# Head experts: summing all heads' experts by a 0/1 product on 32-column tiles, with one output projection a block, and up products on their head's 64 rows

## The diff under test

One sum over the experts, one projection, half-height up products.

The output projection no longer contracts over experts. The gated results of all four pairs of heads are kept (the last two pairs in `gated_late`), and once a block, 8 products with a 0/1 matrix `fold` sum the experts, each pair of heads on its own 32-column tile of the PSUM tile; VectorE copies the sum to SBUF, and 4 products with Wo (128 x 128) give the output. The last pair of heads is added on VectorE instead of GpSimd. Each up product contracts over its head's 64 rows in place of all 128, of which 64 carried zero weights. The units at which preparation, choice, sum and output stand are moved.

```diff
-    PREPARE = {2: ("turn", 0), 3: ("project", 0), 6: ("logit", 0), 26: ("turn_gate", 0), 28: ("turn_gate", 1)}
+    PREPARE = {1: ("turn", 0), 5: ("project", 0), 9: ("logit", 0), 29: ("turn_gate", 0), 30: ("turn_gate", 1)}
-    EXP_AT = 6
+    EXP_AT = 12
-    CHOOSE_AT = {9: (0, 1, 2), 10: (3,), 13: (4,), 14: (5,), 17: (6, 7, 8), 18: (9,), 21: (10, 11, 12),
-                 22: (13,), 23: (14,), 24: (15,)}
+    CHOOSE_AT = {13: (0, 1), 15: (2, 3), 16: (4,), 17: (5, 6), 19: (7, 8), 20: (9,), 21: (10, 11), 23: (12, 13),
+                 24: (14,), 25: (15,)}
-    OUT_AT = timetable((8 * hp + 15 + (0, 1, 4, 5)[n], (hp, n)) for hp in range(HP) for n in range(4))
-    X_AT = 13
-    HEADS_AT = 4
+    SUM_AT, SUMMED_AT, OUT_AT, X_AT = 6, 8, 10, 12
+    HEADS_AT = 7
...
-                m = T.matmul(ps_u[u % 2][:, s, :], w_up_r[:, s, pair, :], up_in[:, parity, hp, :],
+                rows = slice(64 * s, 64 * s + 64)
+                m = T.matmul(ps_u[u % 2][:, s, :], w_up_r[rows, s, pair, :], up_in[rows, parity, hp, :],
                              start=True, stop=True)
...
-        def out(k, hp, n):
-
-            if n == 0:
-                pe.wait_ge(s_gated, HP * k + hp + 1)
-                if hp == 0:
-                    wait(pe, s_dve_x, k)
-                if hp == 0 and k == 0:
-                    pe.wait_ge(before.s_fin_read, before.fins)
-            s, second = divmod(n, 2)
-            for i in (2 * second, 2 * second + 1):
-
-                m = T.matmul(ps_o[:, i, :], gated[:, hp % 2, s, i * P:(i + 1) * P], wo[:, hp * 2 + s, :],
-                             start=(hp == 0 and s == 0 and i == 0), stop=(hp == HP - 1 and s == 1),
-                             skip_group_check=True)
-            if n == 3:
-                m.then_inc(s_wo, 1)
+        def sum_experts(k):
+
+            pe.wait_ge(s_gated, HP * (k + 1))
+            wait(pe, s_dve_x, k)
+            if k == 0:
+                pe.wait_ge(before.s_fin_read, before.fins)
+            for s in range(2):
+                for hp in range(HP):
+                    m = T.matmul(ps_sum[32 * hp:32 * hp + 32, :], fold[:, s, :], gated_of(hp)[:, s, :],
+                                 start=(s == 0), stop=(s == 1))
+            m.then_inc(s_sum, 1)
+
+        def out(k):
+
+            pe.wait_ge(s_summed, k + 1)
+            for i in range(BT):
+                m = T.matmul(ps_o[:, i, :], summed[:, i * P:(i + 1) * P], wo[:], start=True, stop=True)
+            m.then_inc(s_wo, 1)
...
-        add_groups(0, 0)
-        add_groups(0, 1)
-        add_groups(0, 2)
+        for hp in range(HP - 1):
+            add_groups(0, hp)
         with pool.Fori(1, BLOCKS) as k:
-            add_groups(k - 1, HP - 1)
             add_groups(k, 0)
...
+            if v == QUADS - 1:
+                dve.wait_ge(s_read, QUADS * (k + 1))
+                last = gated_of(HP - 1)
+                V.tensor_tensor(last, last, gated1[:], ALU.add).then_inc(s_gated, 1)
+
+        def take_sum(k):
+            dve.wait_ge(s_sum, k + 1)
+            V.tensor_copy(summed[:], ps_sum).then_inc(s_summed, 1)
...
-    a["L1_ffn_wo"] = c(np.tile(get("L1_ffn_Wo").reshape(H1, HD1, D).transpose(1, 0, 2), (8, 1, 1)))
+    a["L1_ffn_wo"] = c(get("L1_ffn_Wo"))
+    fold = blank((8, HD1, 2, 2, HD1), f)
+    for s in range(2):
+        fold[:, :, s, s] = np.eye(HD1, dtype=f)
+    a["L1_ffn_fold"] = fold.reshape(P, 2, 32)
```

More of the change, by code:

```diff
@@ L1265, in head_experts @@
     gated1 = over("ctx_t", "gated1", [P, 2, BLOCK])
-    wo = over("ctx_t", "wo", [P, H1, D])
+    summed = over("ctx_t", "summed", [P, BLOCK])
+    wo = over("ctx_t", "wo", [P, D])
+    fold = over("ctx_t", "fold", [P, 2, 32])
     emb = over("ctx_t", "emb", [P, P])
@@ L1269, in head_experts @@
     w_up = over("k_t", "w_up", [P, 2, PAIRS, P])
+    gated_late = nc.alloc_sbuf_tensor_at("D_gated_late", [P, 2, 2, BLOCK], F32, offset=before.home["k_t"])
     xt = over("k_t", "xt", [P, BLOCK])
@@ L1302, in head_experts, with gated_of @@
     ps_o = before.ps_o[:].rearrange("p a (i d) -> p (a i) d", d=D)
+    ps_sum = before.ps_o[:].rearrange("p a q -> p (a q)")
+    def gated_of(hp):
+        return (gated, gated_late)[hp // 2][:, hp % 2]
     s_w_first = sem("s_w_first")
@@ L1320, in head_experts @@
     s_gate = [sem(f"s_gate{i}") for i in range(GRING)]
+    s_sum = sem("s_sum")
+    s_summed = sem("s_summed")
     s_wo = sem("s_wo")
@@ L1356, in load @@
             sp.dma_start(to[:], io["L1_ffn_" + name]).then_inc(s_w_first, 16)
-        for to, name in ((b_up, "b_up"), (b_down, "b_down"), (wo, "wo")):
+        for to, name in ((b_up, "b_up"), (b_down, "b_down"), (wo, "wo"), (fold, "fold")):
             sp.dma_start(to[:], io["L1_ffn_" + name]).then_inc(s_w, 16)
@@ L1409, in move @@
         sp.wait_ge(s_out, 16 * BLOCKS)
-    W_FIRST, W_ALL = 16 * 5, 16 * 6
+    W_FIRST, W_ALL = 16 * 5, 16 * 7
     ORDERED = [PREPARE[u] for u in sorted(PREPARE)]
@@ L1484, in experts @@
                     job(k + 1, jobs_before(k) + n, kind, arg)
[L1485 to L1491, removed]
+                if u in DOWN_AT:
+                    what, of_before = DOWN_AT[u]
+                    if not of_before:
+                        down(k, *what)
+                    elif not first:
+                        down(k - 1, *what)
+                if u == SUM_AT and not first:
+                    sum_experts(k - 1)
+                if u == OUT_AT and not first:
+                    out(k - 1)
                 if first:
@@ L1509, in all_blocks @@
                 down(BLOCKS - 1, QUADS - 1, s)
-            for hp, n in (what for what, of_before in OUT_AT.values() if of_before):
-                out(BLOCKS - 1, hp, n)
+            sum_experts(BLOCKS - 1)
+            out(BLOCKS - 1)
         return OnTensor(prepare, ready, up, all_blocks)
@@ L1537, in add_groups @@
             pool.wait_ge(s_read, QUADS * k + EG * (hp + 1))
-            to = gated[:, hp % 2]
+            to = gated_of(hp)
             G.tensor_tensor(to, to, gated1[:], ALU.add).then_inc(s_gated, 1)
@@ L1554, in on_gpsimd @@
                 add_groups(k, hp)
-        add_groups(BLOCKS - 1, HP - 1)
         add_bias(BLOCKS - 1)
@@ L1642, in gating @@
             if v % EG == 0:
-                wait(dve, s_wo, HP * k + v // EG - 1)
-                to = gated[:, v // EG % 2]
+                if v == 0:
+                    wait(dve, s_sum, k)
+                to = gated_of(v // EG)
             else:
@@ L1649, in gating @@
                                    ALU.add, ALU.mult).then_inc(s_read, 1)
+            if v == QUADS - 1:
[5 more added lines that the diff above has]
+            V.tensor_copy(summed[:], ps_sum).then_inc(s_summed, 1)
         def add_to_stream(k):
-            dve.wait_ge(s_wo, HP * (k + 1))
+            dve.wait_ge(s_wo, k + 1)
             to = x_sb[:, bass.ds(BT * k, BT), :]
@@ L1665, in experts @@
                 if u == HEADS_AT and not last:
-                    split_heads(k + 1, jobs_before(k) + at[3][0])
+                    split_heads(k + 1, jobs_before(k) + at[5][0])
                 if u in GATING_AT:
@@ L1675, in experts @@
                         choose(k + 1, step)
+                if u == SUMMED_AT and not first:
+                    take_sum(k - 1)
                 if u == X_AT and not first:
@@ L1698, in all_blocks @@
             gating(BLOCKS - 1, 1, QUADS - 1)
+            take_sum(BLOCKS - 1)
             add_to_stream(BLOCKS - 1)
```

## The program it belongs to

```python
def _L1_ffn_ref(x, Wm, bm, expert_emb, W1, b1, W2, b2, Wo, bo):
    BS, L, D = (4, 256, 128)
    H, E, K = (8, 16, 2)
    HD = D // H
    bs, L_, d = x.shape
    h = x @ Wm + bm
    t = h.reshape(bs * L_ * H, HD)
    logits = t @ expert_emb
    w = jax.nn.softmax(logits, axis=-1)
    topw, topi = jax.lax.top_k(w, K)
    hmid = jax.nn.gelu(jnp.einsum('td,edi->tei', t, W1) + b1, approximate=False)
    eo = jnp.einsum('tei,eio->teo', hmid, W2) + b2
    sel = jnp.take_along_axis(eo, topi[:, :, None], axis=1)
    comb = (sel * topw[:, :, None]).sum(axis=1)
    out = comb.reshape(bs, L_, d)
    return out @ Wo + bo
...
x = x + _L1_ffn_ref(_layernorm(x, axis=-1), ...)   # x: 16 x 256 x 128
```

## Baseline

| what | value |
|---|---|
| time, median of 3 runs | 1596.73 us (1595.97 to 1597.35) |
| the profiled execution, its own time | 1600.69 us |
| its span in the trace | 1598.9 us |
| TensorE products, busy | 1422.1 us, 89% |
| ScalarE, busy | 1248.9 us, 78% |
| VectorE, busy | 1022.9 us, 64% |
| granted TensorE clock, mean | 0.96 |

### Its profile

How to read it: one execution, slowest core, us unless ns; L and a number is a source line. 1 busy time by engine, 2 the same in 40 slices (tenths; PEclk the granted TensorE clock), 3 DMA queues, 4 the chain that set the end, 5 groups by cost and what they waited for, 6 DMA issues and landing times.

```text
span 1598.9 us, 44284 instructions
## 1 busy us (share of the span) xinstructions
PE 1422.1 (89%) x18136; PEld 874.1 (55%) x18136; DVE 1022.9 (64%) x2620; ACT 1248.9 (78%) x1537; POOL 360.7 (23%) x280
## 2 busy tenths in 40 slices
PE   3454998998999999999999999999887999999996
PEld 2344988998745555555555555555443545444553
DVE  6996567677535665757657565666466767676641
ACT  0443444555699999999999999999995777878774
POOL 6551475030500020201102020000001212222222
PEclk9676999999999999999999999999998999999999
DMA  9502122442144342344443344342427787778773
GB/s 319 177 1 72 34 73 78 117 109 80 46 118 98 78 104 62 93 102 99 89 93 76 79 115 98 79 89 43 106 41 112 103 128 107 117 114 120 119 104 52
DMA packets 95211, 153.61 MB, mean 96 GB/s; under 512 B 17696, under 2 KB 59936, under 8 KB 94624
## 3 DMA queue, kind: packets, MB, share of 16 engines
q1 hardware_dynamic: 88864, 136.00, 42.2%
q0 software_dynamic: 6144, 14.76, 2.9%
HBM read 40.31 MB, written 18.35 MB: 37 GB/s over the span
## 4 chain that ended last, share of the span: by engine, by line
PE 36%; ACT 28%; issue 16%; DVE 8%; SPq 1%; DVEq 1%; DMA 0%; POOL 0%; ACTq 0%; POOLq 0%
ACT C_probs L2212 26%; PE C_ps_s L1445 7%; PE C_ps_s L1454 6%; PE C_ps_s L865 4%; PE C_ps_s L852 4%; PE C_ps_o L2103 3%; PE C_ps_o L1470 2%; PE C_ps_s L832 2%; PE C_ps_s L2088 2%; PE C_ps_s L821 2%; DVE D_gated L1648 1%; ACT D_hidden L1524 1%; DVE D_hit L1624 1%; PE C_ps_p L2045 1%; DVE C_den_t L2384 1%
## 5 line engine op out<-in xcount | busy, mean ns | idle before, releaser
L2212 ACT ACTIVATE C_probs<-C_ps_s 128x1024 f32<-128x1024 f32 x832 | 767.4, 1104 | 11.7 <-PE C_ps_s L2088 11.3
L2103 PE MATMUL C_ps_o<-C_probs,C_values 128*16 128x256 f32 x6656 | 440.3, 382 | 1.5 <-DVE C_o_t L2380 0.6
L1524 ACT ACTIVATE D_hidden<-C_ps_s,D_b_up 128x1024 f32<-128x1024 f32 x256 | 273.3, 1113 | 84.1 <-PE C_ps_s L1445 82.8
L2088 PE MATMUL C_ps_s<-C_queries,C_keys 32*128 32x256 f32 x3328 | 211.9, 328 | 30.3 <-ACT C_probs L2212 28.5
L2103 PEld LDWEIGHTS C_ps_o<-C_probs,C_values 128*16 128x16 f32 x6656 | 154.0, 96 | 140.2 <-issue 5.2
L2088 PEld LDWEIGHTS C_ps_s<-C_queries,C_keys 32*128 32x128 f32 x3328 | 127.0, 183 | 161.1 <-ACT C_probs L2212 141.6
L1445 PE MATMUL C_ps_s<-D_up_in,D_w_up_r 128*128 128x512 f32 x512 | 187.7, 449 | 17.5 <-ACT D_hidden L1524 17.5
L2257 POOL TENSOR_TENSOR C_o_t<-C_o_t,C_den_t 128x512 f32<-128x512 f32 x32 | 46.8, 1462 | 672.0 <-DVE C_den_t L2384 672.0
L1445 PEld LDWEIGHTS C_ps_s<-D_up_in,D_w_up_r 128*128 128x128 f32 x512 | 77.7, 191 | 129.9 <-ACT D_hidden L1524 84.9
L1648 DVE SCALAR_TENSOR_TENSOR D_gated<-C_ps_s,D_b_down,D_gate 128x1024 f32<-128x1024 f32 x64 | 82.1, 1283 | 95.5 <-PE C_ps_s L1454 95.5
L1454 PE MATMUL C_ps_s<-D_hidden,D_w_down 128*32 128x512 f32 x1024 | 139.6, 619 | 1.1 <-ACT D_hidden L1524 1.1
(11 more groups left out here) (299 smaller groups left out, 2042.3 us busy)
## 6 DMA issues: line engine op xcount, KB each, us to landing
D_gate<-D_gate_t SPq DMA_DIRECT2D x128, 256.0 KB, 6.6
C_keys<-C_k_hi SPq DMA_DIRECT2D x128, 200.1 KB, 4.2
C_ctx_t<-ctx_t_dram SPq DMA_DIRECT2D x16, 800.5 KB, 4.7
C_keys<-C_k_lo SPq DMA_DIRECT2D x64, 200.1 KB, 4.2
B_sorted_rows<-B_zeros SPq DMA_DIRECT2D x2, 2944.0 KB, 14.7
B_unit_in<-B_sorted_rows SPq DMA_DIRECT2D x46, 128.0 KB, 2.3
B_result_rows<-B_unit_out SPq DMA_DIRECT2D x46, 128.0 KB, 1.9
C_queries<-C_q_hi SPq DMA_DIRECT2D x128, 32.0 KB, 2.1
```

What stands on the lines that cost most here:

```text
L1524: nc.scalar.activation(hidden[:, u % RING, :, :], ps_u[u % 2][:], ACT.Gelu, bias=b_up[:, u % PAIRS:u % PAIRS + 1]).then_inc(s_hid, 1)
L2088: m = T.matmul(ps_s[bank(k, 2 * step + j // 2)][:, j % 2, i, :], keys[rows, parity, g, kt * P:(kt + 1) * P], queries[rows, parity, g, :], ...
L2103: m = T.matmul(ps_o[32 * j:32 * j + 2 * DK, g % 2, :], values[:, parity, kt, g * HG + j, :], probs[:, slot(parity, 2 * step + j // 2), j % ...
L2212: nc.scalar.activation(probs[:, slot(parity, n)], ps_s[bank(k, n)][:], ACT.Exp, scale=SCORE_SCALE1).then_inc(s_exp, 1)
```

## Timing with the edit

The edit cost 1.3% of the run time.

The changed kernel takes 1618.51 us (median of 4 runs, 1617.77 to 1621.72) against 1597.04 us for the kernel before beside it: ratio 1.013, 95% interval 1.0112 to 1.0148. It is 21 us slower, where 21 us faster was predicted. The profiled execution has a span of 1617.0 us.

A forecast was written before the change was run, and what follows sets the result against it. ScalarE and TensorE were taken to share the limit in the head experts. Saving 2.1 to 3.1 us a block over eight blocks, less about 1 us at the end, gave about 21 us: 1576 us, range 1554 to 1603.

The forecast's parts named there:

- three up pairs (two up products each) and two down visits (four down products each) between Gelus: Head experts: three up pairs of 0.66 us and two down visits of 1.00 are the path in a 5.26 us quad.
- 0.63 was predicted: Each quad: three shortened up pairs save 0.63 us, about 5 us a block.
- the half-height up pair: Up products on TensorE: if two 64-row products run side by side, a pair takes an estimated 0.45 us for 0.66.
- the sum would cost 2.0 and the projection 0.9 us a block: Units 6 and 10, in quads' tight half: sum and one projection cost their full 2.9 us a block.
- a later and more spread choice on VectorE: VectorE's choosing in full blocks: placed later and more spread, it may give back 0.5 to 1 us a block.
- the 4.6 us that a full block took above eight quads: Full blocks of 46.8 us: the 4.6 above 8 x 5.26 are the preparation and VectorE's choosing.
- 5.0 less 2.9: Each block: about 5 us saved by up pairs, against 2.9 us added by sum and projection.
- The end of the kernel: After the blocks: a shorter last addition replaces GpSimd's, but sum and copy are added, about 1 us worse.
- the other side: Up products: half-height ones do not overlap, still take 0.66 us; time about 1616 us; slower was given 0.16.

## Looking back

### Why the prediction was wrong

The main cause of the measured loss is the moved exponent. Once a block ScalarE stops its Gelus for 3.2 us, for two table loads and an exponent. In the kernel before this came behind the Gelu of unit 6; the change puts it behind unit 12. The changed kernel takes 1618.5 us. With turn, project and logits put back to their old units (2, 3 and 6) and the exponent left at 12 it took 1611.0 us, and with the exponent at 6 as well 1587.1 us: 24 us by this one unit. With all preparation, choice and exponent units back, the otherwise changed kernel took 1576.7 us, 1.4% faster than before, where as changed it is 1.3% slower. Of these 42 us, preparation beside the down visits thus makes about 8, the exponent 24 and the choice and gate units about 10, taken back in this order. The exponent needs the logits, which the change moved to unit 9, so its move was measured only with the logits early.

The stop costs so much for two reasons, both in the trace. At unit 6 it covers TensorE's longest extra work, the sum of 1.9 us and the logits of 1.1 us. Otherwise these make ScalarE wait: 2.03 us at unit 7 and 1.11 us at unit 10 in the changed kernel, and 2.82 us at unit 7 with both at unit 6 and the exponent at 12. At unit 12 nothing extra is left, TensorE stands idle for 2.45 us, and then its granted clock falls from 1.00 to 0.53 in the next 7 us, where a down visit takes 1.93 us and not 1.06. Three useless products in that idle stretch kept the clock at 1.00 in four of the six full blocks, made these some 2.35 us shorter (50.39 to 48.04) and the kernel 7 to 9 us faster (1611.3 us). The exponent's unit makes 4 to 5 us a block (48.6 to 49.6 us with it at 12, 44.4 with it at 6). The estimate from these numbers is that the clock is about half of it and the lost cover the rest; no run filled the idle stretch with the preparation early.

Point by point:

- That three up pairs (two up products each) and two down visits (four down products each) between Gelus pace a quad of four units was right. The last block shows it: a quad went from 5.26 to 4.56 us, 0.70 where 0.63 was predicted.
- That the half-height up pair would take 0.45 us for 0.66 was right: it takes 0.43. The page "TensorE: Matmul & The Clock Gate" of the Trainium skill says, in "Part 3: Packing small matmuls — row/col tiling", that tiles on different row groups of the array overlap. The trace agrees: the two products of a pair together take as long as one of them (0.49 us), where the two on all 128 rows took 0.74 in the last block of the kernel before.
- That the sum would cost 2.0 and the projection 0.9 us a block was about right as work of TensorE (1.9 us for a sum, 1.1 for a projection). It was wrong that they cost this wherever they stand: with the old units the sum lies under ScalarE's stop for the exponent (from 1393.4 to 1395.2 us in a stop from 1392.99 to 1396.22), and no Gelu waits for it.
- The step that failed is the unit table. The prediction gave it a gain of 0.5 to 1 us a block, for a later and more spread choice on VectorE. It priced neither the exponent's move nor the preparation that now stands beside down visits. With the choice and gate units these cost 6.7 us a block (50.39 against 43.67), 42 us in all.
- The prediction put the 4.6 us that a full block took above eight quads down to preparation and choice, and left the exponent out. In the kernel before, the preparation's products take 3.9 us of TensorE in a block (1455.89 to 1502.98) and TensorE stands idle for 1.87 us, of which 1.67 lie behind ScalarE's stop for the exponent and 0.21 wait for the choice. So the preparation was named rightly, but the stop, which the change moved, was in no term.
- The terms were also added up a little wrong: 5.0 less 2.9 is 2.1 us a block, and with 0.5 to 1 us from the choice it is 2.6 to 3.1, not 2.1 to 3.1. The end of the kernel was right: from the last Gelu on it takes 18.7 us for 18.1, where about 1 us more was predicted.
- The time that came out, 1618.5 us, is near the 1616 us named for the other side, but that is luck: the 1616 was for up products that do not run side by side, and they do. It is luck as well that the kernel with the old units took 1576.7 us, the very time that was predicted for the changed kernel: a block there is 3.4 us shorter (43.67 for 47.09), where the terms gave 2.1 to 3.1. With the up products on all 128 rows the changed kernel takes 1631.7 us, so the half-height ones gain about 11 to 13 us in it.
- That the parts of the change could be added up one by one was also wrong in part. The half-height up products alone in the kernel before gave 0.5% (1592.2 us against 1599.6), since the 16 output visits a block then no longer lie in a gap of TensorE: a quad takes 4.97 us, with each output visit at 0.64 us for 0.45. Only with those gone does it fall to 4.56. The lower clock in two of five full blocks took a further part of the gain.
- That the later choice relieves VectorE was wrong as well. In a full block of the changed kernel TensorE's down visit waits 1.28 us for a gating step that stands behind the choice on VectorE. There the step of L1644 took 2.75 us, all five times between 1310 and 1560 us; with the old units the same step took 0.69:

```profile
1491.07 2.75 DVE L1644 SCALAR_TENSOR_TENSOR D_left<-D_chosen,D_weight 128x512 f32<-128x512 f32 x1
...
1497.33 1.07 PE L1463 MATMUL C_ps_s<-D_hidden,D_w_down 128*32 128x512 f32 x8 [1.28 <-DVE D_gated_late L1660]
```

Not settled: how the 10 us between 1587.1 us (choice and gate units as changed) and 1576.7 us (as before) divide between choice and gates; what the half-height up products and what the sum with the one projection are each worth in the old unit table; and why the clock fell behind some exponents and not behind others.

### What to carry to other kernels

When one engine must stop for something fixed (a table load, an exponent), look for the other engine's longest extra work and lay it under the stop; the same work a few units later is paid twice, once as a wait and once as idle time. A timetable moved along with a change is a change of its own: price every entry, or try the change once with the old table. And when TensorE gets less to do, ask where it will stand idle for microseconds, since the clock may halve behind it: here it fell from 1.00 to 0.53 behind an idle stretch of 2.45 us.

### What the runs showed of the hardware

- TensorE's clock went with how its idle time lay, and not only with how much work it had. From 1310 to 1560 us the mean granted clock is 0.99 before and 0.92 in the changed kernel. Three useless products a block raised it to 0.99, and the old unit table raised it to 1.00 with no product added: there TensorE stood idle behind the exponent for 1.41 us and not 2.45.
- Products on 128 rows right behind a 64-row pair took longer than behind products of 128 rows. An output visit of four instructions took 0.45 us between full-height up pairs and 0.64 between half-height ones, where the weight load shows 0.24 us of idle time before it.
- A 128x512 elementwise step of VectorE with two inputs in SBUF takes 0.69 us alone. Beside GpSimd's addition a comparison of the choice took 2.38 us (before) and the step of L1644 2.75 us (changed kernel); in the other of the two kernels each took 0.69. In the changed kernel GpSimd's addition took from 1490.51 to 1493.26 us and VectorE's step from 1491.07 to 1493.82:

```profile
1490.51 2.75 POOL L1553 TENSOR_TENSOR D_gated<-D_gated,D_gated 128x1024 f32<-128x1024 f32 x1 [11.75 <-DVE D_gated L1660]
```

The "GPSIMD Engine Reference" of the Trainium skill lists, in the table of "1. Specifications", SBUF interfaces that GpSimd shares with VectorE, with contention for VectorE instructions that have two SBUF inputs; these rows agree.
